# A column sum moved ahead of the last projection block in each chunk step of a Mamba-2 mixer

## The chip, the cores and the metric

The kernel runs on one core of a Trainium2 chip, as one program with one launch. The metric is the device time of that program in microseconds (us), the median of several runs. Below, PE is the matrix engine, ACT the scalar engine, DVE the vector engine, POOL the general-purpose engine and SP the engine that issues the DMAs.

## The reference

The program is a two-layer model. Layer 0 multiplies a state-space mixer (Mamba-2 style) with an FFN, layer 1 multiplies attention with a mixture of experts. The change touches only the mixer of layer 0. What it computes for one chunk of 128 tokens (`Q`) and one group of 8 heads (512 channels, `GX`), cut to what matters:

```python
hbc = silu(conv1d_causal(x @ W_in_xbc) + conv_b)      # 6 tiles of 128 channels: 4 of x, one of B, one of C
Lmat = exp(segsum(dt * A)); states = B^T (decay * x * dt)
Y = (C B^T * Lmat) (x*dt) + C (prev_state * decay) + D * x
g = Y * silu(gate)
var = mean(g * g, axis=-1)                            # over the 512 channels of the group
out += (g * rsqrt(var + eps) * norm_weight) @ W_out   # 512 channels -> 256
```

The square sum behind `var` is the piece that moves.

## The kernel before

`mixer` works through 128 chunks (8 groups of heads, 2 sequences, 8 chunks of 128 tokens each) in a software pipeline of slots. In slot `c` the first half of chunk `c` is done (decays, transposes, gate of `c + 1`) and the second half of chunk `p = c - 1` (output `Y`, normalisation, output projection). Each engine has its own instruction stream, written out by hand in the order below; semaphores tie them together. An engine never passes over an instruction that waits.

PE in a slot, in this order:

1. `decays(c, 0)`: the exponents of the decay matrix into bank `pd` (first half)
2. `Y` of chunk `p` into bank `py` (lines 919 and 921), which ends with `yd_done`
3. `decays(c, 1)`: second half into the same bank `pd`; it waits until ACT has read the first (`l_done`)
4. `fill(ks[0])`: a projection block, six matmuls (lines 75 to 77) into `pp`, for the convolution of later chunks
5. transposes of chunk `c` into `px` and `pmisc` (lines 932 to 939)
6. `gate(c + 1)`: 12 matmuls into `pgt`
7. the chunk's state into `ps` (line 948)
8. `fill(ks[1])` where the slot has three blocks, then `fill(ks[-1])`
9. the column sum: `zs` (squares of `g`, summed over channels by ACT and POOL) times a column of ones into `pgt[:, 0:1]` (line 956)
10. the output projection into `px[:, 0:256]` (line 963)

There are 18 blocks for 8 chunks, so six of eight slots have two blocks and two have three. A block is 384, 388 or 260 columns wide.

ACT in a slot: two exponentials of `pd` into `lm` (line 996), a SiLU (`squash`, line 986) of each block of the slot before but its first, `init(ks[0])` (line 981), the square `zsq` (line 1004), copies `xtok` and `btok`, the SiLU of the gate `sg` (line 1017), `squash(ks[0])`, `init` of the other blocks, and `ss` (line 1028), which reads the column sum. Exp and SiLU are in different tables, so each slot has two table loads; they are put in by the compiler, directly ahead of the activation that needs them. POOL turns `zsq` into `zt` and `zs` (lines 845 and 848) and `ss` into `rs` (line 856). DVE adds the skip term, multiplies with the gate (`z`, line 1074), runs the convolution taps of each block (line 1053), and scales and adds the output (line 1062) once `rs` is there.

Of the kernel before, what the change touches and what calls it, by code (L numbers as in the profile page):

```python
# [6 lines left out]
ACT = mybir.ActivationFunctionType  # L7
# [9 lines left out]
D = 256  # L17
# [644 lines left out]
def mixer(nc, w_in, conv_w, conv_b, d_skip, norm_w, w_out, XH, XL, cs3, ecs_d, sel_rows, one_rows,  # L662
# [4 lines left out]
    NC = G0 * 2 * CPS  # L667
    with ExitStack() as ctx:
# [11 lines left out]
        zsq, zt, zs = s.sb("zsq", [P, NX, Q]), s.sb("zt", [P, 2, Q]), s.sb("zs", [P, Q])  # L680
# [4 lines left out]
        ss, rs = ([s.sb(f"{n}{j}", [P, 1]) for j in range(2)] for n in ("ss", "rs"))  # L685
        half, eps_sum, zero, one = (s.sb(n, [P, 1]) for n in ("half", "eps_sum", "zero", "one"))
# [3 lines left out]
        px, pmisc, py, ps, pgt, pd = (s.bank(n) for n in ("px", "pmisc", "py", "ps", "pgt", "pd"))  # L690
# [30 lines left out]
        def n_off(c):  # L721

            return c // CPS * (CPS - 1) + c % CPS
# [34 lines left out]
        def wait(eng, sem, n):  # L758
            if n > 0:
                eng.wait_ge(sem, n)  # L760

        with nc.Block() as block:
# [98 lines left out]
            @block.tensor  # L861
            def _(pe):
                def fill(k):
                    it, _, ct, start, cols, _ = block_of(k)
                    if k % 36 == 0:
                        pe.wait_ge(wx_split, 2 * (it // 2 + 1))
                    wait(pe, taps_done, k - 1)
                    at = slice(it % 2 * (T // 2) + start, it % 2 * (T // 2) + start + cols)
                    chans, o = slice(ct * P, (ct + 1) * P), it // 2 % 2
                    for i in range(KD):  # L870
                        last = matmul3(pe, pp[k % 2][:, 0:cols], w_hi[:, o, i, chans], w_lo[:, o, i, chans],
                                       XH[:, i, at], XL[:, i, at], i == 0, i == KD - 1)
                    last.then_inc(proj_done, 1)

                def gate(u):
                    o, at = u // 16 % 2, slice(u // CPS % 2 * (T // 2) + u % CPS // 2 * 2 * Q, u // CPS % 2 * (T // 2) + (u % CPS // 2 + 1) * 2 * Q)
                    if u % 16 == 0:
                        pe.wait_ge(wg_split, 2 * (u // 16 + 1))
                    wait(pe, w_done, u)
                    wait(pe, ss_done, u - 2)  # L880
                    for t in range(2):
                        chans = slice(NXBC + (u % 2 * 2 + t) * P, NXBC + (u % 2 * 2 + t + 1) * P)
                        for i in range(KD):
                            last = matmul3(pe, pgt[:, t * 2 * Q:(t + 1) * 2 * Q], w_hi[:, o, i, chans], w_lo[:, o, i, chans],
                                           XH[:, i, at], XL[:, i, at], i == 0, i == KD - 1)
                    last.then_inc(gate_done, 1)

                def decays(c, i):
                    o = c % 2
                    if i == 0:  # L890
                        pe.wait_ge(cs_in[o], 64 * (c // 2 + 1))
                    wait(pe, l_done, 2 * c + i)
                    for f in range(2):
                        at = slice(f * HQ, (f + 1) * HQ)
                        last = pe.matmul(pd[:, :].rearrange("p (h q) -> p h q", h=4)[:, :, at], ll[o][:, f, :],  # L895
                                         rl[o][:, 4 * i:4 * i + 4, at], start=True, stop=True)
                    last.then_inc(d_done, 1)

                pe.wait_ge(made, 1)

                for c in SLOTS:
                    ks, live, p, e = fills(c), 0 <= c < NC, c - 1, c - 2
                    if live:
                        decays(c, 0)
                    if 0 <= p < NC:

                        def head_out(h):
                            return py[h % 2 * HP:(h % 2 + 1) * HP, h // 2 * Q:(h // 2 + 1) * Q]

                        wait(pe, z_done, p)  # L910
                        if p % CPS:
                            pe.wait_ge(carry_done, n_off(p))
                            pe.wait_ge(ce_done, n_off(p))
                        pe.wait_ge(m_done, p + 1)
                        pe.wait_ge(xdt_done, p + 1)
                        for k in range(NX):
                            if p % CPS:
                                for h in (2 * k, 2 * k + 1):
                                    pe.matmul(head_out(h), carry[:, h * HP:(h + 1) * HP], ce[p % 2][:, h, :], start=True, stop=False)  # L919
                            for h in (2 * k, 2 * k + 1):  # L920
                                last = pe.matmul(head_out(h), xdt[p % 2][:, h * HP:(h + 1) * HP], lm[p % 2][:, h, :],  # L921
                                                 start=p % CPS == 0, stop=True)
                        last.then_inc(yd_done, 1)
                    if live:
                        decays(c, 1)
                    if ks:
                        fill(ks[0])
                    if live:
                        pe.wait_ge(conv_done, conv_count(c) + NX)
                        wait(pe, acc_done, e + 1)  # L930
                        for k in range(NX):
                            last = pe.transpose(px[:, k * P:(k + 1) * P], cv[:, k, cols_of(c)], ident[:, :])
                        last.then_inc(xt_done, 1)

                        pe.wait_ge(conv_done, conv_count(c) + NCT)
                        wait(pe, btok_ready, c)
                        wait(pe, m_done, c)
                        pe.transpose(pmisc[:, 0:N0], cv[:, CT_B, cols_of(c)], ident[:, :])
                        pe.matmul(pmisc[:, N0:N0 + Q], cv[:, CT_B, cols_of(c)], cv[:, CT_C, cols_of(c)], start=True,
                                  stop=True).then_inc(misc_done, 1)  # L940
                    if 0 <= c + 1 < NC:
                        gate(c + 1)
                    if 0 <= p < NC and p % CPS < CPS - 1:

                        pe.wait_ge(btok_ready, p + 1)
                        pe.wait_ge(xdtd_done, n_state(p))
                        wait(pe, carry_done, n_off(p))
                        pe.matmul(ps[:, :], btok[p % 2][:, :], xdtd[p % 2][:, :], start=True, stop=True).then_inc(s_done, 1)
                    if len(ks) > 2:
                        fill(ks[1])  # L950
                    if len(ks) > 1:
                        fill(ks[-1])
                    if 0 <= p < NC:
                        pe.wait_ge(zs_done, p + 1)
                        pe.wait_ge(w_done, min(c + 2, NC))
                        pe.matmul(pgt[:, 0:1], zs[:, :], one[:, :], start=True, stop=True).then_inc(n_done, 1)
                        pe.wait_ge(xtok_ready, min(c + 1, NC))
                        if not live:
                            pe.wait_ge(acc_done, e + 1)
                        if p % 16 == 0:  # L960
                            pe.wait_ge(wo_split, p // 16 + 1)
                        for k in range(NX):
                            last = pe.matmul(px[:, 0:D], z[p % 2][:, k, :], wo[:, p // 16 % 2, k, :],  # L963
                                             start=k == 0, stop=k == NX - 1)
                        last.then_inc(op_done, 1)

            @block.scalar
            def _(act):
# [21 lines left out]
                for c in SLOTS:  # L990
                    ks, live, p = fills(c), 0 <= c < NC, c - 1
                    o = c % 2
                    if live:
                        for i in range(2):
                            act.wait_ge(d_done, 2 * c + i + 1)
                            act.activation(lm[o][:, 4 * i:4 * i + 4, :].rearrange("p h l -> p (h l)"), pd[:, :], ACT.Exp).then_inc(l_done, 1)  # L996
                    for k in fills(c - 1)[1:]:
# [15 lines left out]
                    if 0 <= c + 1 < NC:  # L1013
                        u = c + 1
# [5 lines left out]
                        squash(ks[0])  # L1020
                    if len(ks) > 2:
                        init(ks[1])
                    if len(ks) > 1:
                        init(ks[-1])
                    if 0 <= p < NC:
                        act.wait_ge(n_done, p + 1)
                        wait(act, rs_done, p - 1)
                        act.activation(ss[p % 2][:, :], pgt[:, 0:1], ACT.Identity, bias=eps_sum[:, 0:1]).then_inc(ss_done, 1)

            @block.vector  # L1030
            def _(dve):
# [967 lines left out]
```

## Time and profile before

| | us |
|---|---|
| median of 3 runs | 2559.25 (2553.59 to 2560.0) |
| profiled execution, its own time | 2560.0 |
| its span | 2557.9 |
| PE busy over the span | 2264.5 (89%) |
| DVE, ACT, POOL busy | 1857.7, 1427.6, 1275.0 |
| stretch of the mixer's slots (262 to 1520), PE busy | 1218.20 of 1258.00 |

Busy time of PE is modelled from pipelined matmuls, so in the timeline a matmul's duration reaches into its successor: the distance between two starts tells what one costs. An entry `[0.36 <-POOL mix_zs L848]` at the end of a row says that the engine stood idle 0.36 us before this instruction and that it was released by that POOL instruction. PEld is the weight load that goes ahead of a matmul; matmuls of full fp32 operands count twice or more.

### The profile page before, as it was taken

The numbers are of one execution on the slowest core, as the hardware profiler recorded it, in microseconds if no ns is written. First come the engines' busy times: TensorE is split into PE (matmuls) and PEld (weight loads), VectorE is DVE, ScalarE is ACT, GpSimd is POOL, SyncE is SP. The second block draws the span as 40 slices with busy tenths as digits, with TensorE's granted clock in tenths as the row PEclk, the third lists the DMA queues.
The fourth block names the chain that finished last, engine by engine and source line by source line (L and its number), as shares of the span: only waits on it lengthen the run. The fifth ranks groups of instructions, "written<-read, shape, count | busy, mean of one in ns | idle before, by whom it ended". The sixth has DMA issues, their size and how long they took to land. (4 is left out here: it accounts for less than half of the span.)

```text
span 2557.9 us, 45525 instructions
## 1 busy us (share of the span) xinstructions
PE 2264.5 (89%) x16164; PEld 1796.8 (70%) x16164; DVE 1857.7 (73%) x3274; ACT 1427.6 (56%) x2439; POOL 1275.0 (50%) x1250
## 2 busy tenths in 40 slices
PE   4994899999999999999999972599999996699993
PEld 2784788888888888888888852488888885344432
DVE  5875777777777777777777746677777776777755
ACT  1331787877878787878787741122222224266661
POOL 3453576787767777686876650345545450000000
PEclk9997999999999999999999985799999998799996
DMA  2002112112121121211211111100000002222214
GB/s 89 1 22 109 42 47 81 44 53 81 53 73 53 44 89 47 78 52 44 82 52 53 44 63 38 30 27 28 21 28 28 21 14 78 74 74 76 80 61 136
DMA packets 91519, 141.18 MB, mean 55 GB/s; under 512 B 23328, under 2 KB 60544, under 8 KB 90048
## 3 DMA queue, kind: packets, MB, share of 16 engines
q1 hardware_dynamic: 89280, 133.96, 15.6%
q10 hardware_dynamic: 2048, 4.72, 0.6%
q8 instruction: 114, 1.87, 0.3%
q14 instruction: 77, 0.63, 0.1%
HBM read 118.12 MB, written 20.32 MB: 54 GB/s over the span
## 5 line engine op out<-in xcount | busy, mean ns | idle before, releaser
L1053 DVE SCALAR_TENSOR_TENSOR mix_cv<-mix_pp,mix_cw,mix_cv 128x384 f32<-128x384 f32 (+4 forms) x864 | 490.9, 571 | 219.3 <-ACT mix_cv L981 198.5
L75 PE MATMUL mix_pp<-l0in_XH,mix_w_lo 128*128 128x384 f32 (+2 forms) x576 | 244.3, 424 | 31.1 <-DVE mix_ss L1042 22.9
L1192 POOL TENSOR_TENSOR ffn_hl<-ffn_h,ffn_hh 128x512 fp32r<-128x512 f32 x112 | 144.8, 1293 | 250.1 <-ACT ffn_hh L1250 250.1
L996 ACT ACTIVATE mix_lm<-mix_pd 128x512 f32<-128x512 f32 x256 | 153.3, 599 | 206.0 <-PE mix_pd L895 204.0
L839 POOL TENSOR_TENSOR mix_ce<-mix_ce,mix_cv 128x1024 f32<-128x1024 f32 x112 | 266.8, 2382 | 0.0
L963 PE MATMUL mix_px<-mix_wo,mix_z 128*128 128x256 f32 x1024 | 256.4, 394 | 0.0
L1715 DVE TENSOR_REDUCE att_tops<-att_psc 128x1 f32<-128x512 f32 (+3 forms) x384 | 189.9, 550 | 56.4 <-PE att_psc L1663 32.2
L845 POOL TENSOR_TENSOR mix_zt<-mix_zsq 128x256 f32<-128x256 f32 x128 | 94.2, 736 | 264.0 <-ACT mix_zsq L1004 264.0
L1739 ACT ACTIVATE att_pr<-att_pst 128x1024 f32<-128x1024 f32 (+7 forms) x256 | 156.5, 656 | 104.0 <-PE att_pst L1680 73.6
L1250 ACT ACTIVATE ffn_hh<-ffn_h 128x512 fp32r<-128x512 f32 x112 | 71.1, 635 | 249.0 <-DVE ffn_h L1273 249.0
L981 ACT ACTIVATE mix_cv<-mix_pp,mix_cb,mix_cw 128x384 f32<-128x384 f32 (+1 forms) x288 | 179.0, 622 | 44.8 <-PE mix_pp L77 44.8
L963 PEld LDWEIGHTS mix_px<-mix_wo,mix_z 128*128 128x128 f32 x1024 | 186.9, 193 | 20.6
L1066 DVE SCALAR_TENSOR_TENSOR mix_py<-mix_cv,mix_dsk,mix_py 128x128 f32<-128x128 f32 x512 | 144.5, 350 | 68.4 <-PE mix_py L921 67.4
L921 PE MATMUL mix_py<-mix_lm,mix_xdt 128*64 128x128 f32 x2048 | 192.1, 274 | 0.7 <-DVE mix_lm L1081 0.7
L77 PE MATMUL mix_pp<-l0in_XH,mix_w_hi 128*128 128x384 f32 (+2 forms) x576 | 186.5, 324 | 0.0
L76 PE MATMUL mix_pp<-l0in_XL,mix_w_hi 128*128 128x384 f32 (+2 forms) x576 | 185.8, 323 | 0.0
L919 PE MATMUL mix_py<-mix_ce,mix_carry 128*64 128x128 f32 x1792 | 180.5, 280 | 0.0
L1266 DVE SCALAR_TENSOR_TENSOR ffn_h<-ffn_th,ffn_pg 128x512 f32<-128x512 f32 x112 | 77.0, 687 | 137.3 <-ACT ffn_th L1245 137.3
L996 ACT ACT_TABLE_LOAD x128 | 164.2, 1283 | 2.2
L986 ACT ACT_TABLE_LOAD x126 | 161.7, 1283 | 2.2
L1081 DVE TENSOR_TENSOR mix_lm<-mix_lm,mix_pmisc 128x1024 f32<-128x1024 f32 x128 | 154.9, 1210 | 6.7 <-ACT mix_btok L1012 6.7
L986 ACT ACTIVATE mix_cv<-mix_cv 128x384 f32<-128x384 f32 (+1 forms) x288 | 137.3, 487 | 39.9 <-DVE mix_cv L1053 38.5
(330 smaller groups left out, 6893.0 us busy)
## 6 DMA issues: line engine op xcount, KB each, us to landing
mix_ce<-ecs SPq DMA_DIRECT2D x112, 512.0 KB, 3.6
mix_w_raw<-in_w_in SPq DMA_DIRECT2D x8, 1280.0 KB, 5.5
a_part<-att_sums SPq DMA_DIRECT2D x32, 256.0 KB, 5.1
ffn_raw<-in_wgu SPq DMA_DIRECT2D x56, 128.0 KB, 2.2
mix_ll<-cs SPq DMA_DIRECT2D x384, 4.0 KB
mix_wo<-in_w_out SPq DMA_DIRECT2D x8, 512.0 KB, 6.4
ffn_draw<-in_wd SPq DMA_DIRECT2D x28, 128.0 KB, 2.1
q<-qkv_part SPq DMA_DIRECT2D x24, 128.0 KB, 1.9
```

The source lines that it names most:

```text
L75: pe.matmul(out, l_lo, r_hi, start=start, stop=False)
L76: pe.matmul(out, l_hi, r_lo, start=False, stop=False)
L77: return pe.matmul(out, l_hi, r_hi, start=False, stop=stop)
L839: pool.tensor_tensor(ce[o][:, :, :], ce[o][:, :, :], cv[:, CT_C, cols_of(c)].unsqueeze(1).to_broadcast([P, GH, Q]), ALU.mult).then_inc(ce_ ...
L919: pe.matmul(head_out(h), carry[:, h * HP:(h + 1) * HP], ce[p % 2][:, h, :], start=True, stop=False)
L921: last = pe.matmul(head_out(h), xdt[p % 2][:, h * HP:(h + 1) * HP], lm[p % 2][:, h, :], start=p % CPS == 0, stop=True)
L963: last = pe.matmul(px[:, 0:D], z[p % 2][:, k, :], wo[:, p // 16 % 2, k, :], start=k == 0, stop=k == NX - 1)
L981: act.activation(conv_tile(k), pp[k % 2][:, halo:cols], ACT.Identity, bias=cb[:, it // 2, ct:ct + 1], scale=cw[:, it // 2, ct, 3:4]).then_ ...
L986: act.activation(conv_tile(k), conv_tile(k), ACT.Silu).then_inc(conv_done, 1)
L996: act.activation(lm[o][:, 4 * i:4 * i + 4, :].rearrange("p h l -> p (h l)"), pd[:, :], ACT.Exp).then_inc(l_done, 1)
L1053: last = dve.scalar_tensor_tensor(out, of, cw[:, g, ct, 3 - d:4 - d], out, ALU.mult, ALU.add)
L1715: dve.tensor_reduce(tops[o][:, col:col + 1], psc[PLACE[n, g] % RING][:, 0:end - c], AX.X, ALU.max).then_inc(mx_done, 1)
```

## The change

Three edits in `mixer`:

- PE: the column sum goes ahead of the slot's last block `fill(ks[-1])`. It writes column 256 of bank `px` and no longer column 0 of bank `pgt`; with that the gate no longer waits for `ss_done`, and the column sum waits for `xtok_ready` (ACT has read `px`) and no longer for `w_done`. The output projection, in the same bank `px`, now waits for `ss_done` (ACT has read the sum) and `z_done`.
- ACT: `ss` goes ahead of `init(ks[-1])` and reads `px`.
- ACT: each of the two exponentials gets a second wait, for `yd_done` of chunk `c - 2`.

```diff
                     wait(pe, w_done, u)
-                    wait(pe, ss_done, u - 2)
                     for t in range(2):
...
                     if len(ks) > 2:
                         fill(ks[1])
+                    if 0 <= p < NC:
+
+                        pe.wait_ge(xtok_ready, min(c + 1, NC))
+                        if not live:
+                            pe.wait_ge(acc_done, e + 1)
+                        pe.wait_ge(zs_done, p + 1)
+                        pe.matmul(px[:, D:D + 1], zs[:, :], one[:, :], start=True, stop=True).then_inc(n_done, 1)
                     if len(ks) > 1:
                         fill(ks[-1])
                     if 0 <= p < NC:
-                        pe.wait_ge(zs_done, p + 1)
-                        pe.wait_ge(w_done, min(c + 2, NC))
-                        pe.matmul(pgt[:, 0:1], zs[:, :], one[:, :], start=True, stop=True).then_inc(n_done, 1)
-                        pe.wait_ge(xtok_ready, min(c + 1, NC))
-                        if not live:
-                            pe.wait_ge(acc_done, e + 1)
+                        pe.wait_ge(ss_done, p + 1)
+                        pe.wait_ge(z_done, p + 1)
                         if p % 16 == 0:
...
                         for i in range(2):
+                            wait(act, yd_done, c - 1)
                             act.wait_ge(d_done, 2 * c + i + 1)
                             act.activation(lm[o][:, 4 * i:4 * i + 4, :].rearrange("p h l -> p (h l)"), pd[:, :], ACT.Exp).then_inc(l_done, 1)
...
                         init(ks[1])
-                    if len(ks) > 1:
-                        init(ks[-1])
                     if 0 <= p < NC:
                         act.wait_ge(n_done, p + 1)
                         wait(act, rs_done, p - 1)
-                        act.activation(ss[p % 2][:, :], pgt[:, 0:1], ACT.Identity, bias=eps_sum[:, 0:1]).then_inc(ss_done, 1)
+                        act.activation(ss[p % 2][:, :], px[:, D:D + 1], ACT.Identity, bias=eps_sum[:, 0:1]).then_inc(ss_done, 1)
+                    if len(ks) > 1:
+                        init(ks[-1])
```

PE, the end of the slot of chunk `p = 75` (two blocks, the last 384 wide). Before:

```order
L948 MATMUL mix_ps<-mix_xdtd,mix_btok 128x512 [waits mix_carry_done,mix_xdtd_done,mix_btok_ready]
L75 MATMUL mix_pp<-l0in_XH,mix_w_lo 128x384 [waits mix_taps_done]
L76 MATMUL mix_pp<-l0in_XL,mix_w_hi 128x384
L77 MATMUL mix_pp<-l0in_XH,mix_w_hi 128x384
L75 MATMUL mix_pp<-l0in_XH,mix_w_lo 128x384
L76 MATMUL mix_pp<-l0in_XL,mix_w_hi 128x384
L77 MATMUL mix_pp<-l0in_XH,mix_w_hi 128x384
L956 MATMUL mix_pgt<-mix_one,mix_zs 128x1 [waits mix_w_done,mix_zs_done]
L963 MATMUL mix_px<-mix_wo,mix_z 128x256 [waits mix_xtok_ready]
```

The same place with the change:

```order
L947 MATMUL mix_ps<-mix_xdtd,mix_btok 128x512 [waits mix_carry_done,mix_xdtd_done,mix_btok_ready]
L956 MATMUL mix_px<-mix_one,mix_zs 128x1 [waits mix_zs_done,mix_xtok_ready]
L75 MATMUL mix_pp<-l0in_XH,mix_w_lo 128x384 [waits mix_taps_done]
L76 MATMUL mix_pp<-l0in_XL,mix_w_hi 128x384
L77 MATMUL mix_pp<-l0in_XH,mix_w_hi 128x384
L75 MATMUL mix_pp<-l0in_XH,mix_w_lo 128x384
L76 MATMUL mix_pp<-l0in_XL,mix_w_hi 128x384
L77 MATMUL mix_pp<-l0in_XH,mix_w_hi 128x384
L965 MATMUL mix_px<-mix_wo,mix_z 128x256 [waits mix_z_done,mix_ss_done]
```

The six matmuls of the block moved from ahead of the wait for `zs` to behind it, and the wait for `zs` is now an instruction of its own.

ACT, from the slot of `p = 75` into the next one (`mix_ss` is the reading of the column sum, `mix_lm` the two exponentials). Before:

```order
L986 ACTIVATE mix_cv<-mix_cv 128x384 [waits mix_taps_done]
L981 ACTIVATE mix_cv<-mix_pp,mix_cb,mix_cw 128x384 [waits mix_u_done,mix_proj_done]
L1028 ACTIVATE mix_ss<-mix_pgt,mix_eps_sum 128x1 [waits mix_rs_done,mix_n_done]
L996 ACT_TABLE_LOAD
L996 ACTIVATE mix_lm<-mix_pd 128x512 [waits mix_d_done] x2
```

With the change:

```order
L988 ACTIVATE mix_cv<-mix_cv 128x384 [waits mix_taps_done]
L1029 ACTIVATE mix_ss<-mix_px,mix_eps_sum 128x1 [waits mix_rs_done,mix_n_done]
L983 ACTIVATE mix_cv<-mix_pp,mix_cb,mix_cw 128x384 [waits mix_u_done,mix_proj_done]
L999 ACT_TABLE_LOAD [waits mix_d_done]
L999 ACTIVATE mix_lm<-mix_pd 128x512 [waits mix_yd_done]
L999 ACTIVATE mix_lm<-mix_pd 128x512 [waits mix_d_done,mix_yd_done]
```

`ss` and `init` changed places. The wait for `d_done` left the exponential and stands, as an instruction of its own, ahead of the table load, which waited for nothing before.

## Rows read from the trace of the kernel before

**Rows 1.** Windows: length, busy of PE, PEld, DVE, ACT, POOL, granted clock, DMA.

```profile
262.00:1520.00 1258.00, 1218.20 (x9956) 1044.20 (x9954) 961.33 (x1849) 994.93 (x1712) 910.16 (x892) 1.00 0.17 58
1494.00:1498.00 4.00, 3.91 (x12) 2.80 (x12) 0.20 (x1) 1.55 (x2) 3.17 (x4) 0.58 0.00 0
```

**Rows 2.** Column sum, line 956: idle time before it, total and times, by releaser.

```profile
  POOL mix_zs L848: 85.4, 117
```

**Rows 3.** Timeline of PE, slot of p = 75: start, duration, instruction.

```profile
1011.38 0.39 PE L895 MATMUL mix_pd<-mix_rl,mix_ll 96*128 96x256 bf16 x2
1011.53 0.42 PE L75 MATMUL mix_pp<-l0in_XH,mix_w_lo 128*128 128x384 f32 x1
...
1012.68 0.60 PE L932 MATMUL mix_px<-all_ident,mix_cv 128*128 128x128 f32 x4
...
1015.33 0.74 PE L75 MATMUL mix_pp<-l0in_XH,mix_w_lo 128*128 128x384 f32 x1
...
1017.05 0.38 PE L956 MATMUL mix_pgt<-mix_one,mix_zs 128*128 128x1 f32 x2
1017.30 1.97 PE L963 MATMUL mix_px<-mix_wo,mix_z 128*128 128x256 f32 x8
1019.11 0.38 PE L895 MATMUL mix_pd<-mix_rl,mix_ll 96*128 96x256 bf16 x2
...
1021.32 0.39 PE L895 MATMUL mix_pd<-mix_rl,mix_ll 96*128 96x256 bf16 x2
```

**Rows 4.** Timeline of ACT and POOL, the same slot and the next one's start.

```profile
1015.02 0.62 ACT L1004 ACTIVATE mix_zsq<-mix_z 128x512 f32<-128x512 f32 x1
1016.53 0.47 POOL L848 TENSOR_TENSOR mix_zs<-mix_zt 128x128 f32<-128x128 f32 x1
1018.09 0.25 ACT L1028 ACTIVATE mix_ss<-mix_pgt,mix_eps_sum 128x1 f32<-128x1 f32 x1
1018.36 1.28 ACT L996 ACT_TABLE_LOAD   x1
1019.65 0.60 ACT L996 ACTIVATE mix_lm<-mix_pd 128x512 f32<-128x512 f32 x1
```

**Rows 5.** Timeline of PE and POOL, p = 74 (three blocks), p = 79 (no state).

```profile
1001.31 0.37 PE L75 MATMUL mix_pp<-l0in_XH,mix_w_lo 128*128 128x260 f32 x1
...
1002.11 0.60 PE L932 MATMUL mix_px<-all_ident,mix_cv 128*128 128x128 f32 x4
...
1005.78 0.46 POOL L848 TENSOR_TENSOR mix_zs<-mix_zt 128x128 f32<-128x128 f32 x1
1006.08 0.41 PE L75 MATMUL mix_pp<-l0in_XH,mix_w_lo 128*128 128x384 f32 x1
...
1007.22 0.28 PE L956 MATMUL mix_pgt<-mix_one,mix_zs 128*128 128x1 f32 x2
...
1054.73 0.28 PE L77 MATMUL mix_pgt<-l0in_XH,mix_w_hi 128*128 128x256 f32 x1
...
1057.10 0.38 PE L956 MATMUL mix_pgt<-mix_one,mix_zs 128*128 128x1 f32 x2 [1.02 <-POOL mix_zs L848]
```

**Rows 6.** Timeline, start of the slot of p = 80: PE, ACT, PEld.

```profile
1059.15 0.38 PE L895 MATMUL mix_pd<-mix_rl,mix_ll 96*128 96x256 bf16 x2
1059.72 0.60 ACT L996 ACTIVATE mix_lm<-mix_pd 128x512 f32<-128x512 f32 x1
1060.49 0.11 PEld L895 LDWEIGHTS mix_pd<-mix_rl,mix_ll 96*128 96x128 bf16 x2 [0.17 <-ACT mix_lm L996]
```

**Rows 7.** Timeline of ACT and PE, p = 124, near the mixer's end.

```profile
1493.35 0.60 ACT L1017 ACTIVATE mix_sg<-mix_pgt 128x512 f32<-128x512 f32 x1
1494.09 0.35 PE L956 MATMUL mix_pgt<-mix_one,mix_zs 128*128 128x1 f32 x2 [1.89 <-ACT mix_sg L1017]
1494.31 3.45 PE L963 MATMUL mix_px<-mix_wo,mix_z 128*128 128x256 f32 x8
1497.55 0.63 PE L895 MATMUL mix_pd<-mix_rl,mix_ll 96*128 96x256 bf16 x2
```

## Prediction, made blind

> **What bounds the kernel now.** I read the windows first, then the waits of the line that moves, then one slot of PE's timeline beside ACT's and POOL's. The mixer's slots fill 1258 us of 2558, at a full granted clock of 1.00, with PE busy 1218 us of it [rows 1]. That reads like an engine-bound stretch, where moving a matmul of one column costs nothing. The waits say otherwise: the column sum stood idle before it 117 of 128 times for POOL's `zs`, 85.4 us in total (waits of weight load and matmul taken together) [rows 2]. So `zs` arrives at just the moment at which PE has run out of other work, and the question is what that work is.
>
> In the slot of p = 75, `zs` ends at 1016.53 + 0.47 = 1017.00 and the column sum starts at 1017.05 [rows 3, 4]. The projection block ahead of it, 384 wide, started at 1015.33 [rows 3]. PE computes this block while ACT and POOL make `zs`: it is the cover of the wait. The slot is therefore a ring. PE's second `decays` (1011.38) releases ACT's second exponential; behind it, ACT's table load, SiLU, `init` and `zsq` (1015.02), then POOL's two adds, give `zs` 5.62 us after that `decays`; the column sum lets the output projection go (1017.30), then `decays` (1019.11), `Y`, and the second `decays` again (1021.32), 9.94 us after the one before [rows 3, 4]. The timeline repeats every 8 chunks to within 0.1 us. In six of the eight slots, those with two blocks, the column sum starts 0.05 to 0.1 us after `zs` ends. Only the two slots with three blocks have slack: at p = 74 `zs` ends at 1006.24, soon after the last block started at 1006.08, and the column sum comes at 1007.22 [rows 5].
>
> **Term A, the block behind the column sum.** `zs` does not depend on the slot's last block: at p = 74 it ends long before that block does [rows 5]. So `zs` comes no earlier, PE waits for it with the block still undone, and the block then stands on the ring between column sum and output projection. A block costs what lies between its first start and the next instruction's: 1012.68 - 1011.53 = 1.15 us at 384 columns (I take the same for 388), 1002.11 - 1001.31 = 0.80 us at 260 [rows 3, 5]. The wait of today falls away at its old place, but the ring, not PE's sum of work, sets the time, so the whole block is added. Per 8 chunks: two slots at 0.80 and four at 1.15 make 6.2 us; p = 74's kind: column sum at 1006.29, + 0.25 to the block, + 1.15, gives 1007.69 for the output projection against 1007.36 today, 0.3; the other slot with three blocks 0. In all 6.5 us, 15 times is 98, with three more slots at 0.80 for p = 120 to 122 100. The last five slots have no block; there the new wait for `ss` is bare: 0.38 for the sum, 0.25 for `ss` and 0.2 of handing over against 0.25 today, 0.6 each in three of them (in the other two ACT's gate SiLU holds both versions): 2. A = 102 us. Bounds: 6 x 0.12 and 6 x 0.175 us for pure streaming, 90 in all; with the 1.72 us that a block takes behind the state's matmul (1015.33 to 1017.05, wait included) 130. I take the nearest rows, those of blocks that follow short matmuls, as it would here.
>
> The wait for `ss` ahead of the output projection is covered by the block in the other slots: column sum done after 0.38, `ss` 0.25, with hand-over 0.85 us after its start, and the block's end comes at 0.25 + 0.80 = 1.05 or 1.40. For `ss` to be that early ACT must be free; it is moved ahead of `init(ks[-1])`, and that `init` follows the block's end anyway. The gate's dropped wait for `ss` never released anything in the trace: 0. `init` and the taps of the late block come some 1.4 us later against the column sum, but the next slot starts later by the same: 0.
>
> **Term B, the Exp table load.** Today ACT loads the table right behind `ss` (1018.36 to 1019.64), while PE is still at the output projection, and the first exponential follows at 1019.65 [rows 4]; its `decays` started at 1019.11 and ended at 1019.49 [rows 3]. So the load is hidden. In the changed order the wait for `d_done` stands ahead of the load: it starts only at the end of `decays`, 0.4 us after its start. The exponential then ends 0.4 + 1.28 + 0.6 = 2.3 us after the first `decays` starts, and the second `decays`, which reuses bank `pd`, starts 0.17 us after that [rows 6], at 2.48. Today the distance is 1021.32 - 1019.11 = 2.21 [rows 3]; `Y` no longer covers it: 0.27 us. In the first chunk of a sequence `Y` is half as long and the distance is 1060.49 - 1059.15 = 1.34 [rows 6]: 1.14 us. 111 slots x 0.27 + 15 x 1.14 = 30 + 17 = 47 us. Bounds: 0, if the load were taken ahead of the wait; 126 x 1.28 = 161 if it came wholly on top.
>
> Here the Trainium skill would say more. The row shows a load of 1.28 us and the exponential 0.01 us behind it [rows 4]. ScalarE: Activation LUTs, section "What ACT_TABLE_LOAD costs", has a load of 1.283 us plus a drain of about 1.38 us for each switch. The trace does not agree with a drain behind the load.
>
> **Term C, waits that became instructions.** `n`'s wait for `zs` was carried by the matmul's weight load and now is an instruction of its own, as are both waits for `d_done`. Carried: 1017.00 to 1017.05, 0.05 us [rows 3, 4]. Own: at p = 124 the gate's SiLU ends at 1493.35 + 0.60 = 1493.95, the column sum, which waited for it in an instruction of its own, starts at 1494.09: 0.14 [rows 7]. 0.09 us more, three times in each of some 125 slots, a little less where there is slack: 33 us. On ACT no row shows it; between 0 and 0.2 per wait, 0 to 75; I take PE's difference.
>
> **Term D, the clock.** PE now stands idle between its last covered work and `zs`. Longest in the slot without a state: the gate's last matmul starts at 1054.73 (ends 1055.0), `zs` lets the column sum go at 1057.10 [rows 5], plus C: over 2.2 us, once in 8 chunks. At p = 124 PE idled 1.89 us; the granted clock fell to the lower level, 1.2 GHz, right behind (0.58 over the 4 us from 1494) [rows 1, 7], and the output projection to `decays` took 1497.55 - 1494.31 = 3.24 us instead of 1.81 [rows 3, 7]: 1.43 us. I let that happen behind half of the 16 such waits: 11 us; 0 to 23.
>
> **Sum.** 102 + 47 + 33 + 11 = 193 us on the profiled execution's 2560.0: 2753. The median shown is 0.75 below it: 2752.
>
> **Rivals.**
>
> - R1, the table load stays hidden and the own waits cost nothing, so A stands alone: 2559 + 102 = 2661. For it: in the trace the table load has never stood on the ring. Against it: the order of the instructions, where the wait is ahead of the load in each slot.
> - R2, the clock decides: the waits of the other slots (from 1015.33, where today's block starts, to 1017.1, less the tail of the state's matmul: 1.1 to 1.4 us) [rows 3] also bring it down. Half of the some 94 slots with two blocks at 1.43: 67 more, 2820; all of them 2890. For it: p = 124 [rows 7]. Against it: today's waits of 1.02 us [rows 5] leave the clock at 1.00 [rows 1]. The Trainium skill, TensorE: Matmul & The Clock Gate, Part 1, says that throttled is the default and activity releases it; that would favour this case.
> - R3, each table load drains behind a wait. As a mechanism here, a load that takes twice its row of 1.28 us: 126 x 1.28 = 161 more, 2913. Against it: 0.01 us between load and exponential [rows 4]. This is what the figure on the ScalarE page would make, near enough.
> - R4, not slower but faster: `zs` is late because of something that PE issues in the last block, so it comes earlier when that block is not ahead. Then the idle time before the column sum goes; at most 40 us, PE's idle time in the stretch [rows 1]: 2519. It decides if `zs` ends more than 1.2 us earlier against the second `decays` than the 5.62 us of now. Against it: in the slots with three blocks `zs` comes when the last has hardly begun [rows 5].
> - R5, no change: the ring has slack that the timeline does not show, within 8 us of 2559.
> - R6, `ss` is late on ACT (behind the SiLU of `ks[0]`, or `init(ks[1])`), and the output projection waits for it: 0.25 us x 120 = 30 on top, 2782.
>
> **Chances.** The forecast 0.62, R6 0.08, R1 0.10, R2 0.10, R3 0.03, R4 0.04, R5 0.03. The forecast's own range, from the bounds of A and C and D, is 2700 to 2800. To hold 8 in 10 I reach down to R1 and up to the milder half of R2: 2660 to 2825. A measurement of this kernel tells 0.3% (8 us) from no change. Slower: all but R4 and R5, 0.93; same 0.03; faster 0.04.
>
> **What would show it.** In the profile of the changed kernel: A, in slots with two blocks the idle time before the column sum grows to 1.1 to 1.5 us, and to over 2.2 us where there is no state; the column sum keeps its 5.6 us behind the second `decays`, and the output projection starts 1.2 to 1.4 us behind the column sum. B, the table load starts behind each first `decays`, and the second `decays` waits for ACT 126 times, 2.5 us after the first. C, 0.1 us more between `zs` and the column sum, and between `decays` and exponential or load. D, the mixer's granted clock 0.98 or 0.99 instead of 1.00. The stretch's 1258 us hold 16 rounds of 8 chunks, some 79 us each [rows 1]; they should take about 91. I am wrong if the second `decays` comes 2.2 us after the first, if `zs` moves against it, or if the output projection waits for ACT.

## The result, and the profile of the changed kernel

The changed kernel took 2728.16 us (median of 4 runs, 2727.06 to 2730.19) against 2559.34 us before: a ratio (of the means of the runs) of 1.0666, 95% interval 1.0647 to 1.0685. It is 169 us slower, where 193 were forecast; the time lies inside the range. The profiled execution has a span of 2723.7 us against 2557.9.

The windows of the changed kernel (columns as in [rows 1]): first a stretch that holds all slots, then the 4 us behind one of PE's longest waits.

```profile
262.00:1690.00 1428.00, 1255.64 (x9957) 1059.34 (x9957) 970.18 (x1850) 1009.48 (x1713) 905.43 (x895) 0.98 0.15 51
1161.00:1165.00 4.00, 4.00 (x27) 3.15 (x25) 2.34 (x4) 1.39 (x2) 2.79 (x2) 0.72 0.00 0
```

PE's idle time went from 40 us to 172, its busy time from 1218 us to 1256, part of it at the lower clock. Most of the added time is waiting. Who is waited for, in the changed kernel: idle time before the column sum (line 956, as in [rows 2]), then the same before the exponents of the decays (line 894).

```profile
  ACT mix_xtok L1012: 193.5, 97
  POOL mix_zs L848: 135.5, 113
...
  ACT mix_lm L999: 82.3, 145
```

The first line has to be read with care. The weight load of the column sum now carries the wait for `xtok_ready`, while the wait for `zs` is an instruction of its own ahead of it, so the weight load's idle time is put down to `xtok`. But `xtok` had long been done: at p = 75 it ended at 1113.72, `zs` at 1114.58, and the column sum started at 1114.72. The second line, of the matmuls, has the true releaser. The third line is new; before the change ACT was named ahead of this instruction 19 times, for 9.6 us in all.

These views list the idle time of PEld (the weight load) and of PE (the matmul behind it) apart, so the two figures of one column sum overlap and must not be added. That also holds for [rows 2], whose 117 times and 85.4 us are these two entries of the kernel before (total, times, longest):

```profile
PEld mix_pgt L956 <- POOL mix_zs L848: 52.7, 66, 4.2
PE mix_pgt L956 <- POOL mix_zs L848: 32.6, 51, 4.0
```

So only about half of the 128 column sums had a noticeable wait for `zs`, and not 117 of them. What the argument needs still holds: in 96 of the 128 slots the column sum started 0.05 to 0.1 us after `zs` had ended.

One slot of the changed kernel, PE's timeline, p = 75, to be laid beside [rows 3]:

```profile
1108.93 0.39 PE L894 MATMUL mix_pd<-mix_rl,mix_ll 96*128 96x256 bf16 x2
...
1112.42 1.02 PE L947 MATMUL mix_ps<-mix_xdtd,mix_btok 128*128 128x512 f32 x2
1114.72 0.35 PE L956 MATMUL mix_px<-mix_one,mix_zs 128*128 128x1 f32 x2 [1.28 <-POOL mix_zs L848]
1114.94 0.42 PE L75 MATMUL mix_pp<-l0in_XH,mix_w_lo 128*128 128x384 f32 x1
...
1116.09 1.89 PE L965 MATMUL mix_px<-mix_wo,mix_z 128*128 128x256 f32 x8
1117.81 0.38 PE L894 MATMUL mix_pd<-mix_rl,mix_ll 96*128 96x256 bf16 x2
1120.22 0.39 PE L894 MATMUL mix_pd<-mix_rl,mix_ll 96*128 96x256 bf16 x2
```

and the same of ACT and POOL, beside [rows 4]:

```profile
1112.62 0.61 ACT L1007 ACTIVATE mix_zsq<-mix_z 128x512 f32<-128x512 f32 x1
1113.14 0.58 ACT L1012 ACTIVATE mix_xtok<-mix_px 128x512 f32<-128x512 f32 x1
1114.12 0.46 POOL L848 TENSOR_TENSOR mix_zs<-mix_zt 128x128 f32<-128x128 f32 x1
1115.13 0.25 ACT L1029 ACTIVATE mix_ss<-mix_px,mix_eps_sum 128x1 f32<-128x1 f32 x1
1118.28 1.28 ACT L999 ACT_TABLE_LOAD   x1 [1.32 <-PE mix_pd L894]
1119.57 0.60 ACT L999 ACTIVATE mix_lm<-mix_pd 128x512 f32<-128x512 f32 x1
```

The ring of the slot link by link, before and after (p = 75, us):

| link | before | after |
|---|---|---|
| second `decays` to end of `zs` | 5.62 | 5.65 |
| end of `zs` to column sum | 0.05 | 0.14 |
| column sum to output projection | 0.25 | 1.37 |
| output projection to first `decays` | 1.81 | 1.72 |
| first to second `decays` | 2.21 | 2.41 |

`zs` keeps its distance, the block stands between column sum and output projection, and the second `decays` starts 0.05 us after an exponential that now waits for its table. The wait for `ss`, done at 1115.38, is covered by the block.

### The profile page after: what moved, and what is told of

The parts are those of the page before. It is cut to its first block and busy times, and to the rows that moved or that the text cites. A ratio compares the mean times of both kernels' runs of the same rounds, so it can differ in the third digit from the quotient of the medians.

```text
span 2723.7 us, 45778 instructions
## 1 busy us (share of the span) xinstructions
PE 2303.1 (85%) x16164; PEld 1814.0 (67%) x16164; DVE 1864.1 (68%) x3274; ACT 1442.1 (53%) x2439; POOL 1268.8 (47%) x1250
## 5 line engine op out<-in xcount | busy, mean ns | idle before, releaser
L75 PE MATMUL mix_pp<-l0in_XH,mix_w_lo 128*128 128x384 f32 (+2 forms) x576 | 224.1, 389 | 27.5 <-DVE mix_ss L1045 21.2
L965 PEld LDWEIGHTS mix_px<-mix_wo,mix_z 128*128 128x128 f32 x1024 | 200.8, 201 | 28.0 <-ACT mix_ss L1029 3.3
L956 PEld LDWEIGHTS mix_px<-mix_one,mix_zs 128*128 128x128 f32 x256 | 39.3, 193 | 209.8 <-ACT mix_xtok L1012 193.5
L956 PE MATMUL mix_px<-mix_one,mix_zs 128*128 128x1 f32 x256 | 46.5, 251 | 135.5 <-POOL mix_zs L848 135.5
```

Source lines behind the costliest of these rows:

```text
L75: pe.matmul(out, l_lo, r_hi, start=start, stop=False)
```

## The experiments

Ratios are to the kernel before, run on the same chip. "Undisturbed" means slots at a granted clock of 1.00. Falls of the clock are counted at the column sum of the last chunk of a sequence (p mod 8 = 7), up to p = 119, which makes 15 places; the last slots of the mixer, where the clock falls in the kernel before too, are left out. In order of what they settle:

| kernel | median us | ratio (95%) |
|---|---|---|
| PE edit alone | 2669.3 | 1.0425 (1.0381 to 1.0469) |
| second wait on the exponentials alone | 2602.7 | 1.0166 (1.0124 to 1.0209) |
| changed, `d_done` carried | 2673.3 | 1.0437 (1.0394 to 1.0480) |
| changed, `d_done` and `zs_done` carried | 2672.3 | 1.0430 (1.0387 to 1.0474) |
| changed, column sum behind the block in all slots | 2675.8 | 1.0461 (1.0445 to 1.0477) |
| changed, the same in each sequence's last chunk | 2707.8 | 1.0590 (1.0573 to 1.0606) |
| the same with both waits carried | 2651.6 | 1.0364 (1.0348 to 1.0379) |
| before, square ahead of `init` | 2578.9 | 1.0081 (1.0067 to 1.0095) |
| before, square behind the first SiLU | 2576.6 | 1.0074 (1.0060 to 1.0088) |
| before, column sum behind the output projection | 2534.0 | 0.9897 (0.9882 to 0.9912) |
| the same, `ss` between the exponentials | 2515.2 | 0.9826 (0.9813 to 0.9839) |

### The PE edit alone

```diff
+                    if 0 <= p < NC:
+                        pe.wait_ge(zs_done, p + 1)
+                        pe.wait_ge(w_done, min(c + 2, NC))
+                        pe.matmul(pgt[:, 0:1], zs[:, :], one[:, :], start=True, stop=True).then_inc(n_done, 1)
                     if len(ks) > 1:
                         fill(ks[-1])
                     if 0 <= p < NC:
-                        pe.wait_ge(zs_done, p + 1)
-                        pe.wait_ge(w_done, min(c + 2, NC))
-                        pe.matmul(pgt[:, 0:1], zs[:, :], one[:, :], start=True, stop=True).then_inc(n_done, 1)
```

> The kernel before with the PE edit alone: the column sum goes ahead of the last block, still into pgt, its wait for zs still carried by the matmul; no change on ACT. Theory (the block put on the ring is the main cost): +90 to +105 us from the blocks (about 6.2 us per 8 chunks, less what the bare tail doesn't cost), and 0 to 22 us for the clock, so 2650 to 2685. Rival 1 (most of the loss is the Exp table load that now waits): at most 2600. Rival 2 (the new wait for ss ahead of the output projection is the loss): 2560 to 2580, since this kernel doesn't have it.

2669.3 us, 111 above before, in the theory's range. This kernel has neither the wait for `ss` nor a changed ACT, so neither can be the main cost. The waits of PE for `zs` in it (engine, waited for, total, times, longest), 52.7 and 32.6 us before:

```profile
PEld mix_pgt L954 <- POOL mix_zs L848: 190.2, 111, 4.2
PE mix_pgt L954 <- POOL mix_zs L848: 117.5, 111, 4.0
```

Its eight undisturbed slots take 83.9 us against 78.2, so the blocks cost 5.7 us a round, a little less than the expected 90 to 105 us in all; the lower clock cost the rest, about 1.65 us in each of 14 rounds.

### The second wait on the exponentials alone

```diff
                         for i in range(2):
+                            wait(act, yd_done, c - 1)
                             act.wait_ge(d_done, 2 * c + i + 1)
```

> The kernel before with the second wait (yd_done) on the two exponentials alone. Theory: the table load is taken only after the first decays; first to second decays 2.41 us instead of 2.21 (first chunks of a sequence 2.4 instead of 1.34), exponential 0.06 later; 126 slots give +40 to +48: 2600 to 2607. Rival (the table load stays hidden, an always true wait costs nothing): 2559 within 5. Rival 1 above: over 2650.

2602.7 us, 44 above before, from a wait that is always true when it is reached. The timeline shows how, ACT and PE at the start of one slot:

```profile
1022.49 0.25 ACT L1029 ACTIVATE mix_ss<-mix_pgt,mix_eps_sum 128x1 f32<-128x1 f32 x1
1024.53 1.28 ACT L997 ACT_TABLE_LOAD   x1 [1.79 <-PE mix_pd L895]
1025.83 0.60 ACT L997 ACTIVATE mix_lm<-mix_pd 128x512 f32<-128x512 f32 x1
```

```profile
1024.07 0.38 PE L895 MATMUL mix_pd<-mix_rl,mix_ll 96*128 96x256 bf16 x2
1026.48 0.39 PE L895 MATMUL mix_pd<-mix_rl,mix_ll 96*128 96x256 bf16 x2
```

ACT was free from 1022.74 and stood 1.79 us before a table load that needs nothing from PE. The distance of the two `decays` is 2.41 us.

### The order of the two waits

```diff
-                            wait(act, yd_done, c - 1)
                             act.wait_ge(d_done, 2 * c + i + 1)
+                            wait(act, yd_done, c - 1)
```

> The changed kernel with the two waits of each exponential written in the other order, so that d_done is carried by the exponential and the always true yd_done is the instruction of its own ahead of the table load. All three edits stay. Theory: term B and its part of C go, 40 to 48 us: 2680 to 2688, if the clock falls as often as before; 2660 if it doesn't fall. Rival (the order of two waits on one instruction makes no difference): 2728 within 5.

2673.3 us, 55 below the changed kernel: the same waits in the other order. That is 7 us more than the expected 40 to 48. The undisturbed rounds give 46 (84.5 us against 87.4; first to second `decays` is back at 2.21 and 1.34 us), and the granted clock fell in 11 rounds and not in 13. The rival is out.

```diff
+                        pe.wait_ge(zs_done, p + 1)
                         pe.wait_ge(xtok_ready, min(c + 1, NC))
                         if not live:
                             pe.wait_ge(acc_done, e + 1)
-                        pe.wait_ge(zs_done, p + 1)
```

> As the one before, and the column sum's waits in the other order too, so that zs_done is carried by its weight load. Theory: 0.09 us less in each of 126 slots, 11 us below the kernel before it: 2669 to 2677. Rival (own or carried is the same on PE): no difference to it within 3.

2672.3 us, 1 below the kernel above it, not 11. By total time the rival holds. The timeline has both: `zs` to column sum is 0.05 us in each slot instead of 0.14, but the column sum to output projection took 0.04 us more, so that 0.05 is left (84.0 us for eight undisturbed slots against 84.5). And the granted clock fell in 14 rounds instead of 11, at about 1.6 us each, which costs most of what was won.

### The column sum behind the block again

```diff
+                    behind = True
-                    if 0 <= p < NC:
+                    if 0 <= p < NC and not behind:
+                        column_sum()
                     if len(ks) > 1:
                         fill(ks[-1])
+                    if 0 <= p < NC and behind:
+                        column_sum()
```

> The changed kernel with the column sum behind the last block in every slot, as before the change, but still in px, so that the output projection waits for ss with nothing between. Theory: the block leaves the ring, but ss comes onto it: 0.57 us in each of 128 slots = 73, and the table load and the own waits stay (57): 2689 within 8, clock 1.00. Rival (the wait for ss costs nothing, ACT's reading is fast enough): 2616.

2675.8 us, 13 below the forecast and 5 outside its margin. The clock did not stay at 1.00 either: it fell in 5 of the 15 rounds (p = 15, 23, 31, 39, 71), which the theory had excluded. The other parts of the theory are there, one is smaller: the bare wait for `ss` costs 0.46 us, not 0.57. PE's timeline in this kernel:

```profile
1099.87 0.35 PE L955 MATMUL mix_px<-mix_one,mix_zs 128*128 128x1 f32 x2
1100.57 1.99 PE L969 MATMUL mix_px<-mix_wo,mix_z 128*128 128x256 f32 x8 [0.35 <-ACT mix_ss L1033]
```

0.70 us from column sum to output projection, 0.24 before. So even with the block out of the ring, sharing bank `px`, and with it the wait for `ss`, costs 128 x 0.46 = 59 us: the change's two effects on PE, block or bare `ss`, are alternatives, and both cost.

### Where the clock falls

With `behind = p % CPS == CPS - 1`, only the slot without a state has the column sum behind its block.

> The changed kernel, but in the last chunk of each sequence (p mod 8 = 7, the slot without a state and with PE's longest wait, 2.2 us) the column sum stands behind the last block again. Theory for the clock: this wait is what the granted clock falls behind, 1.6 us each time. Without it the clock stays at 1.00, some 22 us, and the block there leaves the ring against a bare wait for ss, 16 x 0.5 = 8: 2698 within 6, and no lower clock in the mixer's slots. Rival (the other slots' waits of 1.1 to 1.4 us bring the clock down as well): lower clock still in the records, 2715 to 2720.

2707.8 us, 10 above the forecast and 7 below the rival. The granted clock still fell in 9 of 15 rounds, and at the same place, as PE's timeline shows (p = 79, then the start of the slot of p = 80):

```profile
1147.64 0.35 PE L955 MATMUL mix_px<-mix_one,mix_zs 128*128 128x1 f32 x2 [1.18 <-POOL mix_zs L848]
1148.36 3.31 PE L969 MATMUL mix_px<-mix_wo,mix_z 128*128 128x256 f32 x8 [0.36 <-ACT mix_ss L1033]
1151.46 0.64 PE L894 MATMUL mix_pd<-mix_rl,mix_ll 96*128 96x256 bf16 x2
1154.12 0.39 PE L894 MATMUL mix_pd<-mix_rl,mix_ll 96*128 96x256 bf16 x2 [0.89 <-ACT mix_lm L1003]
```

PE waited 1.18 us here. At p = 7 and p = 95 it waited as long, and the clock stayed at 1.00. So the 2.2 us wait is not needed for a fall, and the length of this one wait is not the whole cause.

> The changed kernel with both wait orders turned round (d_done and zs_done carried) and the column sum of each sequence's last chunk behind its block again. Where the last chunk's column sum was put back but the exponentials still waited ahead of the table load, the granted clock still fell 9 times. If that came from the second decays of the next slot waiting 1.1 us longer for the table load, it stays at 1.00 here and the time is some 2672 - 16 x 0.6 - 25 = 2637. If it comes from the waits of 1.0 to 1.4 us in the other slots, it still falls in half of the rounds: 2650 to 2660.

2651.6 us: the clock fell at this place in the second to the fifth round (p = 15, 23, 31, 39) and in none of the eleven others. The time is in the second theory's range, but neither theory says why it should stop. PE's wait there was 1.02 to 1.04 us, as long as in the kernel before [rows 5], where the clock never fell at this place. What is shown, of 15 rounds each: no fall in the kernel before or with the second wait alone; 11 to 14 where PE waits over 2 us once a round and over 0.8 us in most other slots; 9, 5 and 4 in the three kernels whose last chunk has its column sum behind the block, where the wait is 1.0 to 1.5 us and the bare wait for `ss` follows it. What decides which rounds have a fall stays open.

### Is it the ring? Kernels that shorten it

The ring theory says more than that the change costs time: it says that the kernel before has 30 us to gain. First, on ACT, `zsq` ahead of `init(ks[0])`:

```diff
-                    if ks:
-                        init(ks[0])
                     if 0 <= p < NC:
                         act.wait_ge(z_done, p + 1)
                         wait(act, zt_done, p)
                         act.activation(flat(zsq), flat(z[p % 2]), ACT.Square).then_inc(sq_done, 1)
+                    if ks:
+                        init(ks[0])
```

> The kernel before with one swap on ACT: zsq goes ahead of init(ks[0]). Theory (the ring bounds, and zsq on ACT is a link of it): zs comes 0.65 us earlier against the second decays, which takes away the idle time before the column sum up to 0.65 us per slot: about 1.4 us per 8 chunks, 22 us: 2537. Rival (init(ks[0]) later makes the taps late, and PE's last block waits for them in the slots with three blocks, 0.6 us in one or both): 2547 to 2555. Rival (PE is bound by its own work): 2559.

A miss: 2578.9 us, 0.8% slower. `zsq` did come 0.5 us earlier against the second `decays`, as meant, but `init(ks[0])` came later, and with it the taps. ACT's wait for them in this kernel (total, times, longest), and on PE's timeline the start of one last block, in a slot with three:

```profile
ACT mix_cv L986 <- DVE mix_cv L1053: 86.0, 124, 0.9
```

```profile
1055.53 0.45 PE L75 MATMUL mix_pp<-l0in_XH,mix_w_lo 128*128 128x388 f32 x1 [0.37 <-DVE mix_cv L1053]
```

ACT waited 86.0 us for taps, 27.8 before. There is a second loop right beside the ring: block, `init`, taps, SiLU, next `init`. In the slots with three blocks the last block waits for a free bank, and in four of eight slots ACT reaches the Exp table late (first to second `decays` 1.88 us in the first chunk of a sequence, not 1.34, and 2.27 to 2.37 in three others, not 2.21). The rival had its first half.

The gain was small from the start, for a reason that theory and rivals left out: the column sum has a second wait, `w_done`, for ACT's SiLU of the gate, since both use bank `pgt`. The swap does not move that SiLU. In this kernel at p = 75, ACT's SiLU and PE's column sum:

```profile
1025.19 0.61 ACT L1017 ACTIVATE mix_sg<-mix_pgt 128x512 f32<-128x512 f32 x1
1025.94 0.35 PE L956 MATMUL mix_pgt<-mix_one,mix_zs 128*128 128x1 f32 x2
```

`zs` had ended at 1025.44, but the column sum started 0.14 us after the SiLU's end at 1025.80. In the kernel before, this SiLU ended 0.27 us ahead of the column sum in such slots, so an earlier `zs` could gain some 0.13 us a slot there and no more. These slots (p = 71, 73, 75) became 0.14 to 0.16 us shorter.

> As the one before, and where a slot has two SiLUs of earlier blocks, zsq goes ahead of the second as well. Theory: 0.45 us more in two of eight slots, one of which (the last chunk) has 0.4 us of idle time left: 6 us below it: 2531. Rival: no difference to it.

2576.6 us, 2 below the kernel above it, not 6; the rival. The column sum still waits for the gate's SiLU: shortening a link that no longer bounds gains nothing.

Second, the column sum goes the other way, behind the output projection, which doesn't need it:

```diff
                     if 0 <= p < NC:
-                        pe.wait_ge(zs_done, p + 1)
-                        pe.wait_ge(w_done, min(c + 2, NC))
-                        pe.matmul(pgt[:, 0:1], zs[:, :], one[:, :], start=True, stop=True).then_inc(n_done, 1)
+                        pe.wait_ge(z_done, p + 1)
                         pe.wait_ge(xtok_ready, min(c + 1, NC))
...
                         last.then_inc(op_done, 1)
+                        pe.wait_ge(zs_done, p + 1)
+                        pe.wait_ge(w_done, min(c + 2, NC))
+                        pe.matmul(pgt[:, 0:1], zs[:, :], one[:, :], start=True, stop=True).then_inc(n_done, 1)
```

> The kernel before with the column sum behind the output projection on PE (which then waits for z_done itself), nothing else. Theory (zs is a link of the ring; 1.81 us of output projection would cover it): the idle time before the column sum goes, 1.9 us per 8 chunks, 31 us; but ss now ends some 0.5 us after the first decays starts, the Exp table load stands behind it, and the second decays waits to 2.6 us instead of 2.21, 0.4 x 128 = 50: 2580. Rival (ACT's order doesn't hold PE up): 2528.

2534.0 us, 1.0% faster, near the rival's 2528. Both halves of the theory are in the trace, ACT and PE of one slot:

```profile
1002.42 0.26 ACT L1029 ACTIVATE mix_ss<-mix_pgt,mix_eps_sum 128x1 f32<-128x1 f32 x1 [1.17 <-PE mix_pgt L966]
1002.70 1.28 ACT L997 ACT_TABLE_LOAD   x1
1003.99 0.60 ACT L997 ACTIVATE mix_lm<-mix_pd 128x512 f32<-128x512 f32 x1
```

```profile
1002.10 0.28 PE L966 MATMUL mix_pgt<-mix_one,mix_zs 128*128 128x1 f32 x2
1002.24 0.38 PE L895 MATMUL mix_pd<-mix_rl,mix_ll 96*128 96x256 bf16 x2
1004.65 0.39 PE L895 MATMUL mix_pd<-mix_rl,mix_ll 96*128 96x256 bf16 x2
```

PE waits no more for `zs`, and the late `ss` pushes the table load, so the `decays` are 2.41 us apart. I had put that at 2.6, and so the loss some 12 us too high. Two savings I had at nothing: from the output projection to `decays`, with the column sum between them, it is now 1.86 us, where column sum and output projection took 0.24 + 1.81 = 2.05 before, some 24 us over the slots; and the last eight chunks, most of them without blocks, take 11 us less.

Third, the same with `ss` of chunk `c - 2` between the two exponentials of slot `c`, and `rs` on POOL behind `decayed`:

```diff
+                    def root():
+                        if 0 <= e < NC:
+                            act.wait_ge(n_done, e + 1)
+                            wait(act, rs_done, e - 1)
+                            act.activation(ss[e % 2][:, :], pgt[:, 0:1], ACT.Identity, bias=eps_sum[:, 0:1]).then_inc(ss_done, 1)
...
                         for i in range(2):
+                            if i:
+                                root()
                             act.wait_ge(d_done, 2 * c + i + 1)
```

> As the one before, with ss of chunk c - 2 moved on ACT to between the two exponentials of slot c, where ACT waits 1.5 us for PE, and rs on POOL to behind decayed in that slot. Theory: the ring loses the link, ACT's table load is early again, PE is bound by its own instructions: 2528 to 2535, faster than both kernels. Rival 1 (the output's scaling on DVE, which now waits for rs, holds up the skip term and z): 2540 to 2560. Rival 2 (ACT's and DVE's own loop over the blocks bounds, as the swap of the square and init suggested): 2550 or more.

2515.2 us: 1.7% faster than the kernel before and 7.8% (2515.2 / 2728.2) than the changed one, and 13 us beyond the theory's range. One slot, ACT and PE:

```profile
1007.10 1.28 ACT L1008 ACT_TABLE_LOAD   x1
1008.39 0.60 ACT L1008 ACTIVATE mix_lm<-mix_pd 128x512 f32<-128x512 f32 x1
1008.88 0.26 ACT L999 ACTIVATE mix_ss<-mix_pgt,mix_eps_sum 128x1 f32<-128x1 f32 x1
1010.47 0.60 ACT L1008 ACTIVATE mix_lm<-mix_pd 128x512 f32<-128x512 f32 x1 [1.33 <-PE mix_pd L895]
```

```profile
1005.97 1.89 PE L961 MATMUL mix_px<-mix_wo,mix_z 128*128 128x256 f32 x8
1007.69 0.28 PE L966 MATMUL mix_pgt<-mix_one,mix_zs 128*128 128x1 f32 x2
1007.83 0.38 PE L895 MATMUL mix_pd<-mix_rl,mix_ll 96*128 96x256 bf16 x2
1010.04 0.39 PE L895 MATMUL mix_pd<-mix_rl,mix_ll 96*128 96x256 bf16 x2
```

No wait on PE is left from block to `decays` in this slot; the table load is back ahead of `decays`, and `ss` fills a wait that ACT had anyway. Eight slots take 76.2 us instead of 78.2, 32 us over 16 rounds; of the other 13 us, 10 lie in the last eight chunks (75.4 us to 65.4, from one output projection to the other).

## Why the prediction was right, and where its terms missed

The mechanism of each term was in the trace, and the range held the time. The sizes were off, and in both directions:

| term | forecast | measured | by |
|---|---|---|---|
| A, the block behind the column sum | 102 | 87 | PE edit alone, 111 less its lower clock (14 x 1.65) |
| B, the table load, and C on ACT | 47 + 22 | 44 | second wait alone |
| C on PE | 11 | 6 | `zs` to column sum 0.14 instead of 0.05, but 0.04 less from there to the output projection, 126 slots |
| D, the clock | 11 | 24 | below |

They add to 161 of the 169 us; no run takes the other 8 apart. The total came out nearer than its terms: A, B and C are 45 us too high together, and D, too low by 13, and the 8 us that no term holds took part of that back.

**A, too high by 15.** In the kernel with the PE edit alone, column sum to output projection is 1.39 us behind the wider blocks and 1.05 behind the narrow ones, as forecast. What I had not seen is the link behind it: with a block ahead of it, the output projection hands over to `decays` after 1.72 us instead of 1.81. That 0.09 in each slot makes 11 of the 15 us. The bounds (90 to 130) did not hold the value, since they bounded the block and not its neighbour.

**B and C on ACT, too high by 25.** The step that failed is the hand-over from exponential to second `decays`, for which I read 0.17 us off a weight load's idle time [rows 6]. That was not a hand-over: the second `decays` started 0.2 us behind the last matmul of `Y` there, as in all slots of the kernel before, most of which had the exponential done over 1 us earlier. It followed `Y`, not ACT. In the changed kernel the exponential ends at 1120.17 and `decays` starts at 1120.22, 0.05 us. So the distance is 2.41 us instead of 2.57 (2.48 and 0.09 for the own wait), 0.16 in each of 126 slots, 20 us; 0.12 of it is the hand-over, the rest roundings. The own wait ahead of the second exponential costs 0.06 us instead of 0.09. The load itself takes 1.28 us and the exponential starts 0.01 us behind it, also where the load had to wait: no drain behind it here either. R3 is out.

**D, too low by 13.** I had the place and the sign, and took half of 16 falls at 1.43 us. PE's timeline of the changed kernel, the column sums of p = 71 and 72, then of p = 79 and 80 with what lies between:

```profile
1071.67 0.35 PE L956 MATMUL mix_px<-mix_one,mix_zs 128*128 128x1 f32 x2 [2.24 <-POOL mix_zs L848]
1082.55 0.35 PE L956 MATMUL mix_px<-mix_one,mix_zs 128*128 128x1 f32 x2 [1.21 <-POOL mix_zs L848]
...
1159.10 0.35 PE L956 MATMUL mix_px<-mix_one,mix_zs 128*128 128x1 f32 x2 [2.24 <-POOL mix_zs L848]
1160.99 2.99 PE L965 MATMUL mix_px<-mix_wo,mix_z 128*128 128x256 f32 x8
1163.82 0.38 PE L894 MATMUL mix_pd<-mix_rl,mix_ll 96*128 96x256 bf16 x2
1171.61 0.35 PE L956 MATMUL mix_px<-mix_one,mix_zs 128*128 128x1 f32 x2 [1.22 <-POOL mix_zs L848]
```

10.88 us without a fall, 12.51 with one. The same wait of 2.24 us stands ahead of both. 13 of 15 rounds had a fall, and the mean of these 15 slots is 12.5 us, 1.6 above the undisturbed one, 24 us in all. The block, too, now runs behind the wait and at the lower level, 1.2 GHz, which my price for one fall (output projection to `decays`) left out. R2, falls behind the shorter waits, did not come in this kernel: the waits of 1.0 to 1.3 us in its other slots passed at full clock. The Trainium skill (TensorE: Matmul & The Clock Gate, Part 1) says that throttled is the default and that activity releases it. The trace agrees in direction: in the rounds the clock fell only at PE's longest waits, and it came back each time. Which of the waits bring it down, the runs here do not settle.

**The rest.** R1 is refuted by the second wait alone (44 us). R4 is refuted: `zs` kept its distance to the second `decays` (5.65 us against 5.62). R5 is refuted by the result. R6 is refuted: the output projection waited for `ss` five times, 2.9 us in all on its matmuls, and all five are in the last five slots, which have no block; term A had counted those. In the slots with a block the wait for `ss` was covered. The signs named beforehand came for the most part: 1.28 us of idle time at p = 75 (0.98 to 1.29 in slots with two blocks, where 1.1 to 1.5 was forecast), 2.24 without a state, `zs` at its old distance, granted clock 0.98. Two were too large: the second `decays` came 2.41 us after the first and not 2.5, and eight slots take 87.4 us undisturbed and 89.0 with a fall, where about 91 was forecast.

## What to carry to other kernels

Before moving an instruction ahead of others on the engine that looks bound, ask what ends last before it: if it waits for another engine at its present place, the work ahead of it is its cover, and that work goes onto the ring of waits when the two change places. Move such an instruction later instead, behind work that needs neither it nor what it waits for, and then see which engine takes its result and what that one must do next. A second wait on an activation is not free although it is always true: the compiler may set a table load between the two waits, so write first the wait that really waits, and look at the instruction order.

## What the runs showed of the hardware that was not expected

- On PE an instruction started 0.05 us after its releaser's end where it carried the wait itself, and 0.14 us after it where the wait was an instruction of its own ahead; on ACT the difference was 0.06 us.
- The output projection's matmuls took 1.72 us to the next instruction when a block ran ahead of them, and 1.81 us behind the one-column matmul, whether that had waited (p = 75) or not (p = 74).
- The granted clock fell at PE waits of 1.02 and 1.18 us and stayed at 1.00 behind waits of 2.24 us (p = 71 of the changed kernel), and in one kernel fell in the second to fifth of fifteen alike rounds only. The length of one wait doesn't tell.
